# Attention 0 takes its logits on VectorE, and the steps of attentions 2 and 3 get slots of their own

## What was changed

In attention 0 the logits leave TensorE and ScalarE. The gate's weights, 8 rows of 128, are loaded once into every partition (128 x 1024 f32). VectorE multiplies a tile of rows by four of the eight weight rows (128 x 512) in one slot and sums over the channels in the next; a batch of two tiles has four such pairs, in the eight slots from one after the rows are written. The turns, copies and matmuls for the logits go, with their waits on the shared bank.

In attentions 2 and 3 steps that stood in one slot are dealt out to slots that follow: the two gathers' sums, statistics and their moments, the two normalisations, the sum with the residual, and ScalarE's writes of the two tiles of rows. VectorE does a head's maxima before a slot's other work, no longer behind the sums and the statistics. The gathers start two slots earlier, the splits of queries and keys two slots later, the roots three or two later.

```diff
 # attention_wide
-    F_AT, LG_AT = W_AT + 4, W_AT + 5
-    FIRST, LAST = X_AT, (NB - 1) * U + LG_AT + 1
+    G_AT = W_AT + 1
+    FIRST, LAST = X_AT, (NB - 1) * U + G_AT + 4 * TB
-        newT = sb("newT", [P, SEQ])
+        gates, gated = sb("gates", [P, E, P]), sb("gated", [P, E // 2, P])
-                      (onward["gate"][:], onward["gate_in"])]
+                      (gates[:].rearrange("p e c -> p (e c)"), w["gate_row"].partition_broadcast(P))]
...
-                    after(pe, lg_out, before(LG_AT, n + LAG_PV))
...
-                    if (b := at(slot, F_AT)) is not None:
-                        bank_free(slot, False)
-                        turn_new(b)
-                    if (b := at(slot, LG_AT)) is not None:
-                        logits(b, slot)
...
-                    if (b := at(slot, LG_AT + 1)) is not None:
-                        take_logits(b, slot)
-                    if (b := at(slot, F_AT)) is not None:
-                        take_new(b)
...
+                def gate_x(b, q):
+                    t, some = q // 2, slice(E // 2 * (q % 2), E // 2 * (q % 2 + 1))
+                    if b == 0 and q == 0:
+                        dve.wait_ge(in_rest, IN_REST)
+                    dve.wait_ge(x_done, TB * b + t + 1)
+                    after(dve, lg_out, 2 * TB * b + q)
+                    nc.vector.tensor_tensor(gated[:], x_state[:, TB * b + t, :].unsqueeze(1).to_broadcast([P, E // 2, P]), gates[:, some, :], ALU.mult).then_inc(gate_done, 1)
+
+                def sum_logits(b, q):
+                    t, some = q // 2, slice(E // 2 * (q % 2), E // 2 * (q % 2 + 1))
+                    dve.wait_ge(gate_done, 2 * TB * b + q + 1)
+                    nc.vector.tensor_reduce(onward["logit"][:, TB * b + t, some], gated[:], AX.X, ALU.add).then_inc(lg_out, 1)
...
                     if (n := pair(slot, -QK_AHEAD)) is not None:
                         take_qk(n)
+                    for q in range(2 * TB):
+                        if (b := at(slot, G_AT + 2 * q)) is not None:
+                            gate_x(b, q)
+                        if (b := at(slot, G_AT + 2 * q + 1)) is not None:
+                            sum_logits(b, q)
 # attention_small
-    F_AT = Y_AT + (20 if causal else 11)
+    F_AT = Y_AT + (22 if causal else 11)
-    GET_AT, NORM_AT = X_AT - 35, X_AT - 15
-    JOIN_AT, STATS_AT = (X_AT - 18, X_AT - 17) if last["K"] else (X_AT - 21, X_AT - 17)
+    SPLIT_AT = QK_AT + 5
+    GET_AT, NORM_AT = X_AT - 37, X_AT - 12
+    JOIN_AT, STATS_AT = (X_AT - 16, X_AT - 14) if last["K"] else (X_AT - 21, X_AT - 14)
 # GpSimd
-                        if (b := at(s, QK_AT + 3 + step)) is not None:
+                        if (b := at(s, SPLIT_AT + step)) is not None:
                             split_qk(b, step)
-                    if (b := at(s, Y_AT + 4)) is not None:
+                    if (b := at(s, Y_AT + 6)) is not None:
                         root_var(b)
 # ScalarE (write_last and write_x now take one tile each)
-                    if (b := at(s, NORM_AT + 4)) is not None:
-                        write_last(b)
-                    if (b := at(s, Y_AT + 9)) is not None:
-                        write_x(b)
+                    for t in range(TB):
+                        if (b := at(s, NORM_AT + 4 + t)) is not None:
+                            write_last(b, t)
+                        if (b := at(s, Y_AT + (12 if causal else 9) + t)) is not None:
+                            write_x(b, t)
-                    if (b := at(s, V_AT + 2)) is not None:
+                    if (b := at(s, V_AT + 4)) is not None:
                         take_v(b)
 # VectorE (the functions are cut into the steps called here)
-                    if K and (b := at(s, JOIN_AT)) is not None:
-                        join_rows(b)
+                    if (n := head(s)) is not None:
+                        row_max(n)
+                    for k in range(K):
+                        if (b := at(s, JOIN_AT + k)) is not None:
+                            join_rows(b, k)
                     if (b := at(s, STATS_AT)) is not None:
                         stats_last(b)
-                    if (n := head(s)) is not None:
-                        row_max(n)
+                    if (b := at(s, STATS_AT + 1)) is not None:
+                        moments_last(b)
...
-                    if (b := at(s, OT_AT + 4)) is not None:
-                        normalise(b)
+                    for t in range(TB):
+                        if (b := at(s, OT_AT + 3 + t)) is not None:
+                            normalise(b, t)
                     if (b := at(s, Y_AT + 2)) is not None:
+                        add_y(b)
+                    if (b := at(s, Y_AT + 3)) is not None:
                         norm_stats(b)
+                    if (b := at(s, Y_AT + 4)) is not None:
+                        norm_moments(b)
 # program: attention 0 no longer loads the gate into "gate"
-                onward.update(gate=None if layer == 2 else gate, gate_in=None if layer == 2 else d[f"f{layer}_gate"])
+                onward.update(gate=gate if layer in (1, 3) else None, gate_in=d[f"f{layer}_gate"] if layer in (1, 3) else None)
 # lay_out
-    out["f0_gate"] = v["L0_ffn_gate_w"].T
+    out["a0_gate_row"] = v["L0_ffn_gate_w"].reshape(-1)
```

More of the change, by code:

```diff
@@ L95, in attention_wide @@
         psO, psM = ps("O", [P, 2, SEQ]), ps("M", [P, 2, SEQ])
-        onward_psum, onward_ready, lg_psum, lg_out = sem("onward_psum"), sem("onward_ready"), sem("lg_psum"), sem("lg_out")
+        gate_done, lg_out = sem("gate_done"), sem("lg_out")
         in_qk, in_rest, set_up, scaled, w_scaled = sem("in_qk"), sem("in_rest"), sem("set_up"), sem("scaled"), sem("w_scaled")
@@ L236, in bank_free @@
                             return
-                        if (b := at(q, F_AT)) is not None:
-                            pe.wait_ge(onward_ready, b + 1)
-                            return
                 def turn_x(b):
@@ L301, in weigh @@
                     i.then_inc(weighed, 1)
[L303 to L314, removed]
                 def project_out(n):
@@ L384, in take_o @@
                     nc.scalar.activation(OT[:, b % 2, g, :], psO[:, 0, :], ACT.Identity, bias=bv[:, g:g + 1]).then_inc(o_ready, 1)
[L386 to L394, removed]
                 for slot in range(FIRST, LAST + 1):
@@ L918, in take_xT, with take_qk @@
                     nc.scalar.activation(xT[:, b % 2, :], psX[:, 0, :], ACT.Copy).then_inc(xT_ready, 1)
[L920 to L924, removed]
+                def take_qk(b, j):
+                    if j == 0:
+                        act.wait_ge(qk_psum, b + 1)
+                        after(act, split, 4 * (b - 1))
+                    nc.scalar.activation(qk[:, b % 2, j * SEQ:(j + 1) * SEQ], psX[:, j, :], ACT.Identity, bias=bqk[:, j:j + 1]).then_inc(qk_ready, 1)
                 def take_v(b):
@@ L955, in take_max, with write_last, write_x @@
                     nc.scalar.activation(nmT[:, b % 2, :], psA[:].rearrange("p a b -> p (a b)").bitcast(BF16)[0:PARTS * H, 0:SEQ], ACT.Copy).then_inc(nm_ready, 1)
[L957 to L966, removed]
+                def write_last(b, tile):
+                    if tile == 0:
+                        act.wait_ge(l_rooted, 4 * b + 4)
+                    nc.scalar.activation(x_state[:, TB * b + tile, :], ly(b)[:, tile, :], ACT.Identity, bias=lshift[:, b % 2, tile:tile + 1],
+                                         scale=lrstd[:, b % 2, tile:tile + 1]).then_inc(x_ready, 1)
+                def write_x(b, t):
+                    if t == 0:
+                        act.wait_ge(rooted, 4 * b + 4)
+                    nc.scalar.activation(x_state[:, TB * b + t, :], y[:, t, :], ACT.Identity, bias=shift[:, t:t + 1], scale=rstd[:, t:t + 1]).then_inc(x_done, 1)
                 def take_new(b):
@@ L981, in _ @@
                     if (b := at(s, QK_AT + 2)) is not None:
-                        take_qk(b)
-                    if (b := at(s, V_AT + 2)) is not None:
+                        take_qk(b, 0)
+                        take_qk(b, 1)
+                    if (b := at(s, V_AT + 4)) is not None:
                         take_v(b)
@@ L1012, in join_max, with normalise, add_y @@
                     nc.vector.tensor_tensor(nmax[:, b % 2, 1, :], nmax[:, b % 2, 1, :], nmax[:, b % 2, 2, :], ALU.min).then_inc(joined, 1)
[L1014 to L1025, removed]
+                def normalise(b, t):
+                    o = (psA, psB)[t][:].rearrange("p g (j c) -> p (g j) c", c=32)
+                    dve.wait_ge(ot_psum, TB * b + t + 1)
+                    if t == 0:
+                        after(dve, on_psum, b)
+                    nc.vector.reciprocal(rinv[:, t, :], o[:, :, HD]).then_inc(inverted, 1)
+                    dve.wait_ge(inverted, TB * b + t + 1)
+                    nc.vector.tensor_tensor(On[:, t, :].rearrange("p (h c) -> p h c", h=H), o[:, :, 0:HD],
```

(11 more changed lines are left out.)

## The program it belongs to

```python
x = _layernorm(x + _L0_attn_ref(x, ...))       # heads of 64, own layer norm inside
# L0_ffn: logits = tokens @ gate_w.T           # (4096 x 128) x (128 x 8), top 1 of 8
x = _layernorm(x + _L0_ffn_ref(x, gate_w, ...))
x = _layernorm(x + _L1_attn_ref(x, ...));  x = _layernorm(x + _L1_ffn_ref(x, ...))   # top 2 of 8
x = _layernorm(x + _L2_attn_ref(x, ...));  x = _layernorm(x + _L2_ffn_ref(x, ...))   # heads of 8; sign MLP
x = _layernorm(x + _L3_attn_ref(x, ...));  x = _layernorm(x + _L3_ffn_ref(x, ...))   # causal; top 2 of 8
# attention 2 and 3: w = softmax(q k^T * scale [causal in 3]);  (w v) @ w_proj + b_proj
```

## Where the time went without the edit

| | |
|---|---|
| time, median of 3 runs | 2918.98 us (2911.59 to 2920.91) |
| the profiled execution's own time | 2925.58 us |
| its span | 2923.9 us |
| TensorE matmul busy | 2323.7 us (79%) |
| TensorE weight load busy | 1627.0 us (56%) |
| VectorE busy | 1450.9 us (50%) |
| ScalarE busy | 1472.9 us (50%) |
| GpSimd busy | 1377.3 us (47%) |
| mean granted TensorE clock | 0.893 of full |

### One profiled run, no edit

One profiled execution on the slowest core, in us unless ns is written; L12 is line 12 of the kernel. 1 busy time (PEld: TensorE's weight loads), 2 busy tenths in 40 slices (PEclk: granted clock), 3 DMA queues, 4 the chain that ended last, 5 costly groups with the idle time before them and its releaser, 6 DMA issues. The chain is left out here.

```text
span 2923.9 us, 52306 instructions
## 1 busy us (share of the span) xinstructions
PE 2323.7 (79%) x17722; PEld 1627.0 (56%) x17722; DVE 1450.9 (50%) x4042; ACT 1472.9 (50%) x3688; POOL 1377.3 (47%) x2196
## 2 busy tenths in 40 slices
PE   6999999995466999981399589996996999736860
PEld 4666666663464666650399545553553677425740
DVE  3555555554015999983133266772003666421743
ACT  4666666663245999980022146774221666512421
POOL 2444444443317888734533465631003676362255
PEclk9999999998685999995699788998997999867975
DMA  3000000002113222203111143320002333110212
GB/s 137 1 1 1 1 1 1 1 1 71 58 51 97 74 74 74 70 1 114 49 49 48 55 123 87 99 71 8 0 0 73 105 94 90 34 48 27 87 58 62
DMA packets 100387, 153.41 MB, mean 52 GB/s; under 512 B 16850, under 2 KB 69988, under 8 KB 93092
## 3 DMA queue, kind: packets, MB, share of 16 engines
q1 hardware_dynamic: 88356, 128.32, 14.2%
q0 software_dynamic: 11776, 21.81, 2.5%
HBM read 99.85 MB, written 48.24 MB: 51 GB/s over the span
## 5 line engine op out<-in xcount | busy, mean ns | idle before, releaser
L181 POOL TENSOR_SCALAR A_prob<-A_prob,A_rinv 128x256 f32<-128x256 f32 x512 | 235.4, 478 | 372.7 <-DVE A_rinv L433 372.7
L1008 DVE TENSOR_REDUCE A_nmax<-A_S 128x2 f32<-128x512 f32 (+1 forms) x512 | 309.1, 621 | 184.0 <-PE A_S L787 87.2
L939 ACT ACTIVATE A_PT<-A_E 128x512 f32<-128x512 f32 (+1 forms) x512 | 273.1, 547 | 149.5 <-PE A_E L810 66.1
L428 DVE TENSOR_REDUCE A_nmax<-A_S 128x2 f32<-128x512 f32 x256 | 164.8, 685 | 161.2 <-PE A_S L271 161.2
L371 ACT ACTIVATE A_prob<-A_S,A_nmax 128x256 f32<-128x256 f32 x512 | 234.8, 477 | 4.9 <-DVE A_nmax L428 4.9
L1825 POOL COPY L_wr<-L_w 128x1024 f32 (+1 forms) x144 | 104.3, 726 | 246.9 <-PE L_k L1899 124.7
L1818 POOL DMA_INDIRECT sent<-x_state,row x160 | 154.6, 966 | 118.8 <-DVEq L2074 71.0
L1590 DVE TENSOR_SCALAR_CACHE_REDUCE A_D<-A_S 128x256 f32<-128x256 f32 x512 | 193.4, 416 | 17.2 <-PE A_S L1373 12.6
L1596 DVE COPY A_PT<-A_T 128x512 f32<-128x512 f32 x256 | 174.8, 685 | 19.3 <-PE A_T L1386 18.9
L1386 PE MATMUL A_T<-ident_sb,A_D 128*128 128x128 f32 x1024 | 161.3, 281 | 27.2 <-ACT A_D L1515 14.6
L1992 ACT ACTIVATE L_silus<-L_k 128x512 f32<-128x512 f32 x72 | 43.0, 597 | 261.8 <-PE L_k L1895 261.8
(11 more groups left out here) (383 smaller groups left out, 5984.4 us busy)
## 6 DMA issues: line engine op xcount, KB each, us to landing
A_QS<-stack_q SPq DMA_DIRECT2D x144, 192.0 KB
A_KS<-stack_k SPq DMA_DIRECT2D x144, 192.0 KB
L_xe<-sent SPq DMA_DIRECT2D x46, 256.0 KB
results<-L_ye SPq DMA_DIRECT2D x46, 256.0 KB
stack_q<-A_parts SPq DMA_DIRECT2D x48, 192.0 KB
stack_k<-A_parts SPq DMA_DIRECT2D x48, 192.0 KB
L_w<-f_w SPq DMA_DIRECT2D x24, 256.0 KB, 10.3
sent<-A_zeros SPq DMA_DIRECT2D x9, 512.0 KB
```

The costliest lines, as they stand in the source:

```text
L181: nc.gpsimd.tensor_scalar(prob[:, n % NP, j, t, :], prob[:, n % NP, j, t, :], rinv[:, n % NP, j, t:t + 1], 1.0, ALU.mult, ALU.mult).then_i ...
L428: nc.vector.tensor_reduce(nmax[:, n % NP, j, :], psS[n % 2][j][:], AX.X, ALU.max, negate=True).then_inc(maxed, 1)
L939: nc.scalar.activation(PT[:, n % RING, :], psE[n % 2][:, 0:BLOCKS, :].rearrange("p a b -> p (a b)"), ACT.Exp, scale=scale).then_inc(expd, 1)
L1008: nc.vector.tensor_reduce(nmax[:, b % 2, :, h], view, AX.X, ALU.max, negate=True).then_inc(maxed, 1)
```

## Expected

TensorE was taken to bound attention 0 (busy 49.2 of 50 us), and VectorE's late maxima to be its largest wait in attention 2. 2919 - 14.5 - 10 gave about 2895 us, 8 in 10 between 2876 and 2912 us.

## Timing with the edit

New time over old: 0.9966, so close to no change.

The changed kernel takes 2908.01 us (median of 7 runs, 2904.51 to 2914.33) where the kernel before takes 2918.98 us: 11 us less, a ratio of 0.9966 with a 95% interval of 0.9950 to 0.9983. A gain of 24 us was forecast. The profiled execution took 2914.33 us, with a span of 2912.6 us.

A forecast was written before the change was run, and what follows sets the result against it.

The forecast's parts named there:

- Attention 0, forecast 14.5 us less: Attention 0, bound by TensorE: about 21 us gained for 16 batches, less costs at start and tail, about 14.5 us less.
- The loop: Attention 0's batches: taking the logits' turns, matmuls and waits off TensorE saves 19.9 us in 15 batches, about 21 for 16.
- TensorE's waits: Attention 0: waits of 4.7 + 0.5 + 0.4 us for the logits' copies and bank go.
- The busy time of the logits' turns and matmuls: Attention 0: 6.6 + 7.7 us of TensorE's busy time in 15 batches goes.
- The start: Start of attention 0: ScalarE waits for all weights and 0.5 MB more must land, costing about 2.5 us.
- The tail: End of attention 0: eight VectorE operations (5.5 us) replace about 1.5 us of work after the last rows, costing 4 us.
- Attention 2, forecast 10 us less: Attention 2: dealing out VectorE's steps gains 8 us of TensorE's wait for the maxima and 2 us of clock.
- TensorE's largest wait: Attention 2: 15.3 us for maxima, late where VectorE has normalisations, sums and statistics in one run; half, 8 us, goes.
- The clock, forecast 2 us less: Attention 2: TensorE's clock falls to 0.83 in a stretch; 2 us of gain is taken for it.
- Attention 3, forecast 0 to 1 us: Attention 3: TensorE is busy 50.0 of 50 us, so reordering the other engines gives nothing, 0 to 1 us.
- The way to the other side: Attention 0: VectorE's extra operations cost TensorE 0.3 us in 128 slots (38 us), about 2925 us; slower by over 0.3%: 0.07.

## Looking back

### Why the prediction was right about attention 0 and wrong about attention 2

**The main cause.** The change takes 11 us off, and all of it is attention 0: with only the rewritten attentions 2 and 3 the kernel measured 1.0010 of before (0.9995 to 1.0025). In attention 2 the dealing out of VectorE's steps does what it should, but beside four indirect gathers in a row, once in each batch, TensorE's signals to VectorE and ScalarE rise late, up to 2.9 us after the matmul began where 0.23 to 0.65 us is usual without gathers. In the new order VectorE and ScalarE then start over 2 us late, TensorE waits for them in turn, and its clock often falls behind that wait. With the gathers left out the changed kernel took 2868.27 us and the kernel before 2893.50 us, 25 us apart. With them the two are 11 us apart. The gathers cost the new order about 38 us and the old one about 22 us, and that difference is the lost gain.

**Attention 0, forecast 14.5 us less, measured 11.2 us.** TensorE bounds it, and taking the logits off TensorE shortens it: that was right. The terms were off singly. The loop was to give 21 us and gave 16.0 us by the last P times V. TensorE's waits fell as forecast, between 100 us and nearly the loop's end from 14.3 to 8.6 us. The busy time of the logits' turns and matmuls, forecast as 14.3 us in 15 batches, is the term that was too large: a matmul's end is modelled and the next one starts before it, and from start to start these matmuls take 11.6 us, idle times included. That makes some 3 of the missing 5 us; the rest is not explained. The start was to cost 2.5 us for the larger load and cost 0.4 us: ScalarE's first copy came at 22.11 us, before at 21.75 us. The tail was to cost 4 us and cost 4.1 us: from the last rows to the last logits it went from 2.8 to 7.0 us. These rows of VectorE's timeline are the last rows written and the last sum:

```profile
688.98 0.60 DVE L441 TENSOR_SCALAR x_state<-A_s,A_mv,A_rstd 128x128 f32<-128x128 f32 x2
...
695.55 0.69 DVE L455 TENSOR_REDUCE logit<-A_gated 128x4 f32<-128x512 f32 x1
```

**Attention 2, forecast 10 us less, measured 1.3 us more.** This is the step that failed. The prediction read TensorE's largest wait, the one for VectorE's maxima (15.3 us in 240 us), as VectorE's own run of sums and statistics, and took half of it as gained. Without gathers that reading holds: the kernel before keeps 13.2 us of that wait in 230 us, the changed kernel has TensorE busy 20.00 of 20 us, and the time from the first to the last score is 259.3 us in place of 275.9. What failed is the step from that wait to the time: that nothing else would hold TensorE once the wait was gone, with the gathers' price put at nothing. The late starts beside them were in the trace of the kernel before, as idle times of VectorE and ScalarE that ended within 0.04 us of one another (1835.26 and 1835.30 us). In the old order they left TensorE waiting 0.4 to 0.9 us a batch, in the new one mostly 1.4 to 2.2 us at once. TensorE's two largest waits of the new order, which stand behind the gathers, make 14.1 us in 241 us (7.9 and 6.2 us), so of the old wait's 15.3 us about 1 us went, and not 8.

**The clock, forecast 2 us less.** It went the other way: between 1720 and 1960 us TensorE was granted the lower level, 1.2 GHz, for about 24 us in the kernel before and about 41 us in the changed one. In the batch at 1810 us TensorE stood idle for 1.7 us, and from 1812 us it was granted the lower level; after waits of 2.22 and 1.48 us in two other batches it stayed at 2.4 GHz. In the kernels without gathers, or with plain loads in their place, the clock was 1.00 in every stretch of 20 us from 1720 to 1900 us.

**Attention 3, forecast 0 to 1 us.** It gave 1.2 us by the table loads, with TensorE busy 50.00 of 50 us before and after.

**The way to the other side**, VectorE's extra work delaying the maxima in attention 0, did not happen: TensorE is busy 49.63 of 50 us there, and VectorE still waits for the scores, not they for it. Its time was also summed wrongly: 38 us on top of the 2895 us of the forecast are 2933 us, not 2925.

**What stays open.** Four things narrow the cause: the late starts vanish with the gathers, they vanish when plain loads of as many bytes stand in the gathers' place, they stay when the stacked transfers (the copies of queries and keys that SyncE starts) are moved behind the gathers, and VectorE and ScalarE begin 0.02 us after a signal of TensorE that is itself late. In the batch at 1810 us two such signals rose 0.04 us apart whose matmuls had begun 0.22 us apart, which speaks for late signals rather than late matmuls but does not show it. By which path a row of indirect gathers delays them, and why the late start that is shown comes about 3.5 us after the first gather in the old order and about 6 us in the new one, no run settles. The Trainium skill, "SBUF — State Buffer", section "SBUF: two separate sides", says that on the engines' side only the pair of ports that VectorE and GpSimd share causes contention, and that ScalarE never waits there. The trace of the batch at 1810 us agrees in that neither engine was held at a port: each began 0.02 us after TensorE's signal.

### What to carry to other kernels

When one wait is removed, another may take its place: price the change by leaving out the suspect (here the gathers) in both versions, since the versions differ by 11 us with the gathers and by 25 us without. Where two engines start within 0.04 us of one another after a long idle time, look at when the signals that they waited for rose: here both came late from a third engine, TensorE. The indirect gathers in a row on GpSimd were not free for the other engines, though nobody waited for their data, and moving them needs GpSimd's whole order in view: placed ten slots later, with the roots of the layer norm behind them, they cost some 30 us more.

### What was not expected of the hardware

- Four indirect gathers of 128 rows of 512 bytes in a row, each 0.95 us busy and 1.25 us from start to start, go with late signals of TensorE: a signal rose up to 2.9 us after its matmul began, and VectorE and ScalarE started after 1.6 to 2.7 us of idle time at once. Four plain loads of the same size take 2.21 us in all and show none: every signal rose within 0.65 us.
- The length of TensorE's waits alone did not tell when its clock fell: two waits of 0.91 and 0.82 us in a batch of the kernel before were followed by the lower level, two of 0.86 and 0.82 us in another batch were not, and in the kernel after one of 1.67 us was, one of 2.22 us not.
- VectorE's product of two tensors in SBUF takes 0.69 us when GpSimd is idle (in the tail of attention 0) and 0.78 us in the mean beside GpSimd's work.
